# Two wide attention layers: the wait for the read back of N moves from the end of the fold to TensorE in the attention

### Which function is being tuned?

```python
def xattn(x, context, Wq, Wk, Wv, Wo, bo):      # 16 heads of 64, context: 77 rows of 192
    q, k, v = heads(x @ Wq), heads(context @ Wk), heads(context @ Wv)
    attn = softmax(einsum('bhid,bhjd->bhij', q, k) * 64 ** -0.5)
    return einsum('bhij,bhjd->bhid', attn, v).reshape(b, n, 1024) @ Wo + bo

x = x + xattn(_layernorm(x), ctx_768, ...)      # layer 0
...
x = x + xattn(_layernorm(x), ctx_768, ...)      # layer 2
```

### What was edited?

The wait on `N_in` at the end of the fold's SyncE program is taken out, and the attention's TensorE program gets it, once, after the first scores and the first two turns of x and ahead of the loops. The signal is made by the caller, and its base is moved on after the attention. The third user of `attention` (in the layer 3 attention) passes no signal, and nothing changes there.

```diff
 def wide_attention(...):
         N = c.sb(st, "att_N", [P, B, HJC, D])
-        wide_fold(c, wq, wk, wv, wo, scratch, M, N, first)
-        attention(c, M, None, N, bo, None, beside)
+        N_in = c.sig("fold_N_in")
+        wide_fold(c, wq, wk, wv, wo, scratch, M, N, N_in, first)
+        attention(c, M, None, N, bo, None, beside, N_in)
+        N_in.base += 32 * B
@@ wide_fold, SyncE, last lines
                 sp.dma_start(N[:, b, 0:full, :], ...).then_inc(N_in.handle, 16)
                 sp.dma_start(N[0:HJ - full * P, b, full, :], ...).then_inc(N_in.handle, 16)
-            sp.wait_ge(N_in.handle, N_in.at(32 * B))
@@ wide_fold, after its block
-    N_in.base += 32 * B
@@ attention, TensorE
             turn(0, 0)
             score(0, 0, 0)
             turn(1, 1)
+            if N_in is not None:
+                pe.wait_ge(N_in.handle, N_in.at(32 * B))
             for b in range(B):
```

More of the change, by code:

```diff
@@ L228, in wide_attention, with wide_fold @@
         N = c.sb(st, "att_N", [P, B, HJC, D])
-        wide_fold(c, wq, wk, wv, wo, scratch, M, N, first)
-        attention(c, M, None, N, bo, None, beside)
-def wide_fold(c, wq, wk, wv, wo, scratch, M, N, first=None):
+        N_in = c.sig("fold_N_in")
+        wide_fold(c, wq, wk, wv, wo, scratch, M, N, N_in, first)
+        attention(c, M, None, N, bo, None, beside, N_in)
+        N_in.base += 32 * B
+def wide_fold(c, wq, wk, wv, wo, scratch, M, N, N_in, first=None):
     nc = c.nc
     filled, mm, rounded = c.sig("fold_filled"), c.sig("fold_mm"), c.sig("fold_rounded")
-    by_act, by_dve, N_in = c.sig("fold_by_act"), c.sig("fold_by_dve"), c.sig("fold_N_in")
+    by_act, by_dve = c.sig("fold_by_act"), c.sig("fold_by_dve")
     arrived = {n: c.sig(f"fold_W{n}_in") for n in "vokq"}
@@ L402, in wide_fold, with attention @@
     by_act.base += by_vector.count(False)
-def attention(c, M, score_bias, N, bo, oT, beside=None):
+def attention(c, M, score_bias, N, bo, oT, beside=None, N_in=None):
     nc = c.nc
```

### Where does the old version spend its time?

One profiled execution on the slowest core, in us unless ns is written; L12 is line 12 of the kernel. 1 busy time (PEld: TensorE's weight loads), 2 busy tenths in 40 slices (PEclk: granted clock), 3 DMA queues, 4 the chain that ended last, 5 costly groups with the idle time before them and its releaser, 6 DMA issues. The chain is left out here.

```text
span 2068.2 us, 24081 instructions
## 1 busy us (share of the span) xinstructions
PE 1746.9 (84%) x8362; PEld 1333.9 (64%) x8362; DVE 1270.8 (61%) x2898; ACT 687.8 (33%) x1145; POOL 458.6 (22%) x389
## 2 busy tenths in 40 slices
PE   6998488999656689969996999483999899899998
PEld 5887277888523345446665887272996545799975
DVE  4787665644499855559443787334883378566654
ACT  4332237666233311022223323141332221245430
POOL 0000154555345120022120000112001022322214
PEclk8999689999776789989998999696999999999999
DMA  8200446555300021020105000542000220255525
GB/s 277 85 1 1 130 143 209 168 183 142 114 21 21 1 66 56 10 59 1 41 1 172 0 1 0 180 132 78 0 1 0 72 92 0 66 171 174 174 72 101
DMA packets 158175, 166.14 MB, mean 80 GB/s; under 512 B 42468, under 2 KB 128734, under 8 KB 157947
## 3 DMA queue, kind: packets, MB, share of 16 engines
q1 hardware_dynamic: 148635, 140.32, 21.6%
q0 software_dynamic: 9440, 24.53, 5.5%
HBM read 126.96 MB, written 38.76 MB: 80 GB/s over the span
## 5 line engine op out<-in xcount | busy, mean ns | idle before, releaser
L617 ACT COPY att_PT<-att_ps_PT 128x512 f32<-128x512 f32 x96 | 66.5, 693 | 246.1 <-PE att_ps_PT L468 242.9
L481 PE MATMUL att_ps_O<-att_N,att_PT 128*128 128x256 f32 x640 | 145.6, 383 | 0.4
L458 PE MATMUL att_ps_S<-att_M,att_xT 128*128 128x512 f32 (+1 forms) x576 | 131.2, 385 | 8.7 <-DVE att_xT L529 8.7
L481 PEld LDWEIGHTS att_ps_O<-att_N,att_PT 128*128 128x128 f32 x640 | 119.0, 190 | 17.5 <-issue 1.3
L458 PEld LDWEIGHTS att_ps_S<-att_M,att_xT 128*128 128x128 f32 x576 | 106.2, 203 | 30.7 <-DVE att_xT L529 10.0
L1770 PE MATMUL m_ps_H<-xT,m_S 128*128 128x512 f32 x256 | 115.1, 603 | 2.6 <-POOL m_tok_t L1727 2.6
L1117 DVE TENSOR_TENSOR m_Y<-m_ps_O,m_b 128x256 f32<-128x256 f32 x58 | 24.2, 424 | 141.0 <-PE m_ps_O L1010 140.8
L535 DVE TENSOR_REDUCE att_mx<-att_ps_S 128x16 f32<-128x1232 f32 x48 | 69.2, 1442 | 55.2 <-PE att_ps_S L458 41.8
L946 POOL DMA_INDIRECT m_X<-token_rows,m_source x58 | 69.5, 1199 | 118.2 <-PE m_ps_T L984 82.1
L544 DVE TENSOR_REDUCE att_rs<-att_probs 128x16 f32<-128x1232 f32 x48 | 68.9, 1436 | 33.7 <-ACT att_probs L612 33.7
L1834 PE MATMUL m_ps_H<-m_XTh,m_Wh 128*128 128x320 f32 x256 | 81.5, 318 | 8.2 <-DVE m_Wl L2057 6.5
(11 more groups left out here) (565 smaller groups left out, 4274.1 us busy)
## 6 DMA issues: line engine op xcount, KB each, us to landing
m_W<-in_L_ffn_ew SPq DMA_DIRECT2D x48, 512.0 KB, 4.9
m_W<-in_L_ffn_w SPq DMA_DIRECT2D x40, 512.0 KB
slot_outputs<-m_Y SPq DMA_DIRECT2D x45, 256.0 KB, 2.3
xT<-in_L_ffn_w SPq DMA_DIRECT2D x18, 512.0 KB, 4.8
slot_rows<-zeros SPq DMA_DIRECT2D x29, 256.0 KB
scratch<-fold_rows SPq DMA_DIRECT2D x4, 1232.0 KB
att_N<-scratch SPq DMA_DIRECT2D x4, 1152.0 KB, 7.1
token_rows<-xn SPq DMA_DIRECT2D x8, 512.0 KB, 4.6
```

Source lines behind the costliest of these rows:

```text
L458: last = nc.tensor.matmul(ps_S[:, lo:hi], xT[of_x][:, j, k, :], M[of_m][:, k, b, lo:hi], start=(q == 0), stop=(q == len(terms) - 1 and sco ...
L481: last = nc.tensor.matmul(ps_O[:, 0:D], PT[:, j, k, :], N[:, b, k, :], start=(k == 0), stop=(k == HJC - 1))
L617: nc.scalar.copy(PT[:, j, lo:hi, :], ps_PT[:, lo * P:hi * P].rearrange("p (k n) -> p k n", n=P))\
```

### How fast was the old version?

| | before |
|---|---|
| median of 3 runs | 2057.89 us |
| lowest, highest | 2054.93, 2063.46 us |
| profiled execution, its own time | 2069.98 us |
| its span in the profile | 2068.2 us |
| mean granted clock of TensorE | 0.906 |
| TensorE matmul busy | 1746.9 us (84%) |
| VectorE busy | 1270.8 us (61%) |
| ScalarE, GpSimd busy | 687.8 us (33%), 458.6 us (22%) |

### Did it help?

The kernel needs nearly the same time, 0.31% less.

| | before | with the change |
|---|---|---|
| median of 22 runs each | 2057.32 us | 2051.99 us |
| lowest, highest | 2045.35, 2068.33 us | 2036.98, 2058.74 us |
| span of the profiled execution | 2068.2 us | 2048.2 us |
| last part of M to first norm, layer 0 and layer 2 | 4.26 and 5.59 us | 0.52 and 0.52 us |
| first scores (18 products), layer 0 and layer 2 | 6.29 and 6.18 us | 5.04 and 5.39 us |

M is the matrix of the attention's scores and N the matrix of its output product; the norm is the first work of VectorE in the attention. The ratio of after to before is 0.9969, with a 95% interval from 0.9954 to 0.9984: 6.4 us less, between 3.3 and 9.5 (the two medians themselves differ by 5.3 us). Single runs of one kernel spread over 22 to 23 us, so the 20 us between the two profiled spans are no measure of the change.

The account below looks back on a forecast made before the run. The prediction took the read back of N at the end of each wide fold to bound the kernel. Saving 3.9 and 5.2 us, about 9 us in all, gave 2057.9 - 9 = 2049 us, range 2044 to 2055.

Parts of the forecast that it names:

- The main cause: End of both wide folds: no engine works until N is read back; meeting once M is whole saves 3.9 and 5.2 us.
- The one term that was only estimated: End of each wide fold: the engines' meeting still costs 0.4 us, estimated from the gap between wait's end and norm.
- That the idle time is on the path, and lasts to the end: VectorE's 4.27 and 5.60 us idle are on the path; data and meetings order everything behind, so the shift lasts.
- That the moved wait costs nothing: After the first scores: TensorE comes to the wait at about 46 us, N landed near 41 us, so no cost.
- The strongest way to no gain: Layer 0: zero fills and bias load delay N's product, clock stays low longer; 2057 to 2059 us, no separate chance given.
- The clock's share: First scores of each attention: TensorE's clock rising sooner or later can give or take up to about 2 us.

### Why was the prediction right, and where it missed?

The forecast was 2049 us, 9 us less, mainly by taking 3.9 and 5.2 us of idle time off the path at the end of the two wide folds. The measured median is 2051.99 us, and the ratio says 6.4 us less, between 3.3 and 9.5. Below, M is the matrix of the attention's scores, N the matrix of its output product, the norm the first work of the attention, and the gap the idle time of VectorE between the last part of M and the norm.

**The main cause: at the end of each wide fold all engines waited for the read back of N, which nothing needs until a product much later (23.94 and 25.10 us behind M).** Shown. The gap fell from 4.26 to 0.52 us and from 5.59 to 0.52 us, 8.8 us together, against the forecast's 9.1. The one term that was only estimated, 0.4 us for the meeting, is 0.52 us.

**That the idle time is on the path, and lasts to the end,** was argued from meetings and data. Six further kernels bear it out. The table has the sums of the two gaps against those of the kernel before, each from one trace, and the time against it; the copies are transfers of 1 MB from DRAM to DRAM, queued ahead of the last two read backs:

| kernel | gaps, change in us | time, change in us (95%) |
|---|---|---|
| wait moved, both layers | -8.8 | -6.4 (-9.5 to -3.3) |
| wait moved in layer 0 alone | -3.7 | -4.9 (-10.3 to 0.6) |
| wait in the fold, 1 MB copy ahead of it | +2.4 | +3.1 (-1.9 to 8.0) |
| wait moved, the same copy | -8.7 | -8.0 (-13.8 to -2.1) |
| wait in the fold, TensorE kept busy | -0.6 | -0.6 (-6.0 to 4.7) |
| wait in the fold, four copies | +22.6 | +23.3 (15.0 to 31.3) |
| wait moved, four copies | +5.6 | +5.6 (0 to 11.1) |

Over a range of 31 us every interval holds the change of its gaps, and a line through zero, fitted to the seven rows by their intervals, gives 0.9 us of time for 1 us of gap (about 0.7 to 1.1). Most of that comes from the four copies with the wait in the fold. So nothing has to be found to explain why 6.4 us came and not 8.8: the difference is within the spread, and whether part of the 2.4 us is really given back somewhere cannot be told from these runs.

**That the moved wait costs nothing** was right. TensorE reaches it with 3.44 us of idle time still ahead of it for another operand, and this idle time is the same (3.44 or 3.45 us) in every kernel, with none, one or four copies ahead of N. By the traces N had landed 5.7 and 3.6 us before TensorE came to the wait, and with one copy ahead of it still 3.9 and 1.5 us before; with four copies the meeting came later too, so the wait was not put to a harder test there. The Trainium skill, DMA: Bandwidth & Descriptors, Rules for kernel authors, has this as a rule: issue a transfer early, compute, and wait on its semaphore late. The traces agree with it, by these figures.

**The strongest way to no gain, a collision of the zero fills and the bias load with the last read back in layer 0,** did not come. With the wait moved in layer 0 alone, the first product with N came 20.24 us after M where it came 23.94 us after it before. The time that the forecast gave to this rival, 2057 to 2059 us, did not add up either: 2057.9 us less the 5.2 us of layer 2 is 2052.7 us, and the 2 us per attention allowed for the clock bring that to 2056.7 us at most.

**The clock's share was sized too small for a single execution, and no part of the change's gain can be put down to it.** The forecast allowed 2 us either way per attention. In the trace of the change the clock rose sooner and the way from M to the first product with N shrank by 6.16 and 6.96 us, that is 2.4 and 1.9 us more than the gaps. With the wait moved in layer 0 alone, and with the one copy behind the moved wait, the same idle time left the first scores of layer 0 at 6.49 and 6.48 us, against 5.04: the extra came in some executions and not in others. The traces of all kernels but the one with TensorE kept busy say the same. From the norm to the first product with N, the five attentions behind a gap of 0.5 to 0.6 us took 17.3 to 19.7 us, 18.4 in the mean, and the nine behind a longer gap 16.6 to 19.7 us, 18.5 in the mean. Were the extra a steady gain, the whole would be 13.1 us, outside the interval. Where TensorE was kept busy through the wait, the first scores of layer 2 took 3.72 us where they had taken 6.18, and the gaps were still there; the kernel took 0.9997 of the time before, an interval (-6.0 to 4.7 us) too wide to show 2.5 us.

**What the two profiled spans add.** They differ by 20 us. Of this, 13.1 us lie at the two fold ends; the rest arose where nothing was changed. The timeline has the first product of the layer 2 fold at 1095.70 us before and at 1086.02 us after, 9.7 us earlier, though only 6.0 us had been won by the first product with N in layer 0. No run isolated that rest. Single executions of one kernel lie up to 23 us apart, and the shorter ones mostly have the higher mean granted clock: with the change, 2036.98 us at 0.920 and 2058.74 us at 0.909. The two profiled executions have 0.906 before and 0.913 after, which points the same way.

### What carries over to other kernels?

A wait at the end of a stage, where all engines meet, makes every engine pay for it. Put a wait for a transfer with the engine that uses the data, ahead of the first use; its gain is then the time between the last real work of the stage and the first of the next, less about half a microsecond for the meeting (0.52 us here), and it can be read off the profile beforehand. A transfer issued at the end of a stage can still hold the meeting by its issue alone, so a moved wait does not protect against much queued work (gaps of 6.58 and 8.88 us behind four copies of 1 MB). When the expected gain is below the spread of single executions, enlarge the wait in both versions and compare those.

### What did the runs show of the hardware?

- The issue of a transfer can take long. The small read back (80 rows of 1 KB) took SyncE 0.6 to 3.4 us to issue in the kernels without copies or with one, and 8.3 to 9.0 us when four copies of 1 MB were queued ahead of it. With the wait moved this was on the path: the gaps were 6.58 and 8.88 us although nothing waited there for N.
- With the wait in the fold, one copy of 1 MB ahead of the last read backs delayed the meeting by only 0.9 and 1.5 us, four of them by 11.8 and 10.8 us: the cost is far from proportional. How much of it comes from the issue time above was not taken apart. From the start of its issue to landing the small read back took 8.3 and 7.7 us without a copy (before the change), 8.8 and 9.1 us behind one, 17.0 and 16.2 us behind four.
- The time at which TensorE's clock falls is no fixed time after its last product. It had fallen by 36 us before the change, less than 2 us after the last product at 34.34 us. In the kernel with one copy and the moved wait the last product ended at 34.47 us, TensorE did nothing for 3.96 us, and its next work, two transposes from 38.43 to 38.84 us, still ran at the higher level; the clock fell at about 39 us:

```profile
37.00:39.00 2.00, 0.41 (x2) 0.20 (x2) 1.08 (x3) 0.12 (x1) 0.18 (x1) 1.00 0.96 334
39.00:41.00 2.00, 1.24 (x3) 1.05 (x4) 0.42 (x1) 0.25 (x1) 0.00 (x0) 0.50 1.10 342
```

  The Trainium skill, TensorE: Matmul & The Clock Gate, What's actually happening, says that the hardware watches activity in free-running windows. These two falls agree with that, and it would explain why the same idle time costs one execution more than another; no run here shows the windows themselves.
